# Odd 16-query blocks of the near tiles fetch their selected key rows by indirect DMA instead of one-hot products

## The chip, the cores and the metric

The kernel runs on one core of one Trainium2 chip. The metric is device time in microseconds (us). The median of three runs of the kernel before is 1866.38 us (1855.41 to 1870.06). The granted clock of TensorE has two levels, 1.2 and 2.4 GHz; the profile prints the mean over a stretch as a share of the higher one.

## What is computed

The program is a block of two feed-forward/attention units around a sparse attention. Only the sparse attention is touched. Cut from the reference:

```python
s_i = relu(einsum('bthd,bsd->bths', q_i, k_i))        # 4 index heads, B=2, L=1024
I   = einsum('bths,h->bts', s_i, idx_w)
I   = where(local, inf, I); I = where(causal, -inf, I)   # local: the last LW=64 positions
_, idx = top_k(I, 96)                                 # 64 local ones and 32 selected ones
key_c  = (c_kv @ W_uk)[bi, idx]
value  = (c_kv @ W_uv)[bi, idx]
kr_sel = (x @ W_kr)[bi, idx]
key_r  = _pope(kr_sel, angles_k)                      # angle by rank in the list
scores = (q_c . key_c + q_r . key_r) * scale          # 8 heads
out    = softmax(scores) @ value
```

Each query attends to its 64 local keys and to the 32 that the index scores select from the positions before those. For the selected ones the kernel has to bring together, for each query, 32 rows of a table of keys and values that are scattered over the sequence.

## The kernel before

There are 16 tiles of 128 queries, 8 of each batch. Eight phases (`PHASES`) take one far tile (numbers 4 to 7 of a batch) and one near tile (3, 2, 1, 0) each. A phase has 16 blocks of 16 queries (`PER`), 128 blocks in all (`NB`). In a phase the blocks alternate in pairs: two of the far tile, two of the near tile, and so on (`place`). Blocks are called by their number in the phase, 0 to 15: far ones are 0, 1, 4, 5, 8, 9, 12, 13 and near ones 2, 3, 6, 7, 10, 11, 14, 15.

**Two ways to the selected rows.** A far block gets its 16 x 32 rows by four indirect DMAs of 128 rows from `kv_rows` in HBM, issued by GpSimd (`pool_sel`, L736) into one of six buffers `G` (`GR`). Buffer d is issued again when the block that used it six gathers before has been mixed (`ob_done`). TensorE turns the four 128x128 pieces (L1112). I call the four DMAs of one block a burst. A near block is made by TensorE alone: for each chunk of 128 table rows and each of three bf16 parts of the table, one product of the table with a 128x512 one-hot matrix (L1118) that VectorE made (`dve_onehot`, L1806) from a list of indices that SyncE broadcasts to all partitions (`sp_near`). The number of chunks is the near tile's number, and one more in its second half or for tile 0 (`chunks`). By this the eight phases have 84, 60, 36, 24, 84, 60, 36, 24 one-hot products. A near block also turns its values back by four small transposes (L1149) and needs a wider copy on ScalarE (L1385, 384 columns instead of 256).

**The chain of a block.** keys (TensorE, L1112 or L1118) -> times angles (VectorE, L1814) -> scores (TensorE, L1131, L1134, L1137) -> minimum (VectorE, L1823) -> exponential (ScalarE, L1392) -> reciprocal (VectorE, L1828) -> scaling (ScalarE, L1398) -> turned (TensorE, L1146, L1149) -> copy (ScalarE, L1385) -> mixed with the values (TensorE, L1162, L1165). It crosses from TensorE to another engine three times before the last step and is laid out three blocks deep: in step i TensorE turns block i, makes the keys of block i+3, scores block i+2 and mixes block i. All engines run hand-written orders, with semaphores between them.

**Selection.** In between, TensorE and ScalarE make the index scores of the next phase (`INDEX`, L1099, L1363) and VectorE takes the best 32 of them in 11 steps a tile (`STEPS`, L1791, L1793, L1795). A far tile's list goes through TensorE and ScalarE into `IDX` (L1093, L1356), which the indirect DMAs read; a near tile's goes to HBM as f16 (`bidh`). The selection of phase q's tiles runs during phase q-1 and ends with block 9 of that phase.

Of the kernel before, what the change touches and what calls it, by code (L numbers as in the profile page):

```python
# [16 lines left out]
P = 128  # L17
# [59 lines left out]
def position(d):  # L77

    q, k = divmod(d, 8)
    return q * PER + 4 * (k // 2) + k % 2  # L80
# [48 lines left out]

ONEHOTS = onehots()  # L130
# [104 lines left out]
def build(nc, ins, const_ap, rot_ap, mask_ap, out):  # L235
# [10 lines left out]
    with ExitStack() as ctx:  # L246
# [58 lines left out]
        bidf = sb("bidf", [P, 2, NSEL])  # L305
        bidh = sb("bidh", [P, 2, NSEL], F16)
        near0 = sb("near0", [P, NSEL])
# [136 lines left out]
        ix_done, ix_out, sc_used, far_ready, near_ready, idx_ready = (sem(n) for n in ("ix_done", "ix_out", "sc_used", "far_ready", "near_ready", "idx_ready"))  # L444
# [266 lines left out]
        def pool_sel(pool):  # L711
            pool_rstd(pool, 3)
            pool.wait_ge(x_ready, 1)
            pool.wait_ge(xn_ready, NG * 2)
            pool.memset(KVS[:, :, ROWKV:], 1.0)
            pool.drain()
            pool.memset(KL[0:P // 2, :, :], 0.0)
            pool.memset(KL[P // 2:, :, 0:LW], 0.0)
            pool.drain()
            pool.memset(RT[P // 2:, :], 1.0)  # L720
            pool.wait_ge(mask_loaded, 16)
            pool.drain()
            pool.tensor_copy(maskb[:, :, :].rearrange("p v n -> p (v n)"), MASKF)
            pool.drain()
            pool.memset(spare[:, 10:11], 0.0).then_inc(padded, 1)
            pool.wait_ge(kv_stored, 16 * B)
            for q in range(PHASES):
                for k in range(8):
                    d = 8 * q + k
                    if d >= GR:  # L730
                        pool.wait_ge(ob_done, position(d - GR) + 1)
                    if k == 0:
                        pool.wait_ge(idx_ready, 3 * (q + 1))
                        pool.wait_ge(ix_out, IX_AT[2 * q, None, None] + 1)
                    for g in range(GB):
                        pool.indirect_dma_start(G[d % GR][:, g, :], None, kv_rows,  # L736
                                                bass.IndirectOffsetOnAxis(ap=IDX[:, q, k * GB + g:k * GB + g + 1], axis=0))\
                            .then_inc(gathered[d % GR], 16)
# [229 lines left out]
        def pe_sel(pe):  # L968
# [52 lines left out]
            pe_index(pe, INDEX[IX_AT[0, None, None]])  # L1021
# [62 lines left out]
        def pe_index(pe, unit):  # L1084
# [6 lines left out]
            if half is None:  # L1091
                pe.wait_ge(far_ready, s // 2 + 1)
                pe.transpose(o[0:NSEL, 0:P], bidf[:, s // 2 % 2, :], ident).then_inc(ix_done, 1)  # L1093
                return
# [7 lines left out]
        def pe_keys(pe, x):  # L1102
# [5 lines left out]
            if far:  # L1108
                d = 8 * q + k
# [29 lines left out]
        def pe_turned(pe, x):  # L1139
# [7 lines left out]
            if not far:  # L1147
# [5 lines left out]
        def pe_mixed(pe, x):  # L1153
# [9 lines left out]
            for g in range(GB):  # L1163
                rows = G[(8 * q + k) % GR][:, g, 2 * DR:ROWKV] if far else pts[:, 2 * P + g * DC:2 * P + (g + 1) * DC]
                m = pe.matmul(o[:, g * STRIP:(g + 1) * STRIP], rows, pts[:, P + g * STRIP:P + (g + 1) * STRIP],  # L1165
                              start=False, stop=True, skip_group_check=True)
# [106 lines left out]
        def act_sel(act):  # L1273
# [37 lines left out]
            act_index(act, INDEX[IX_AT[0, None, None]])  # L1311
# [34 lines left out]
        def act_index(act, unit):  # L1346
# [5 lines left out]
            if half is None:  # L1352
                q = s // 2
                src = o[0:NSEL, 0:P].rearrange("p (g t) -> p t g", t=4)
                for t in range(4):
                    m = act.activation(IDX[t * NSEL:(t + 1) * NSEL, q, :], src[:, t, :], ACT.Copy)  # L1356
# [21 lines left out]
        def act_turned(act, x):  # L1378

            far = place(x)[1]  # L1380
# [3 lines left out]
            n = 2 * P if far else 3 * P  # L1384
# [361 lines left out]
        def dve_select(dve, unit):  # L1746
# [17 lines left out]
            if step == "out":  # L1764
                f = bidf[:, q % 2, :]
                if s % 2 == 0:
                    if q >= 2:
                        dve.wait_ge(ix_done, IX_AT[s - 4, None, None] + 1)
                    dve.tensor_copy(f, bidx[:, :])
                    dve.drain()  # L1770
                    dve.tensor_scalar(f, f, float(tile // TB * L), None, ALU.add).then_inc(far_ready, 1)
# [4 lines left out]
                if tile % TB == 0:  # L1776
                    dve.tensor_copy(near0[:, :], bidx[:, :])
                    dve.drain()
                    dve.tensor_tensor(near0[:, :], near0[:, :], cst("keep"), ALU.mult)
                    dve.drain()  # L1780
                    dve.tensor_tensor(fh, near0[:, :], cst("fill"), ALU.add).then_inc(near_ready, 1)
                else:
                    dve.tensor_copy(fh, bidx[:, :]).then_inc(near_ready, 1)
# [13 lines left out]
        def dve_onehot(dve, x):  # L1797

            q, far, tile, k = place(x)
            if far:  # L1800
# [132 lines left out]
```

## Time and profile before

| | before |
|---|---|
| median of three runs | 1866.38 us |
| profiled execution | 1870.4 us, span of its instructions 1868.2 us |
| sparse loop, 128 blocks | 735.5 to 1302.2 us of the span, 566.7 us |
| TensorE busy in the loop | 460.3 us |
| VectorE, ScalarE, GpSimd busy in the loop | 347.8, 244.4, 222.6 us |
| granted TensorE clock, whole span | 0.865 |
| one-hot products in the program | 408 |
| bursts (gathered blocks) | 64, of which 6 before the loop |

The span is the time from the first to the last instruction of the program. Busy times are unions of an engine's instructions; matmuls overlap each other, so the busy time of TensorE is not its time at peak. A row of the chain or of the waits that says "remote" or "another core or an unknown queue" means, on this one-core program, that the semaphore which ended the wait was counted up at a moment when no recorded instruction had just ended. One that says "issue" is time for which the profile shows no releaser.

### The profile page before, as it was taken

What the parts mean: (1) busy time and instruction counts of PE and PEld (TensorE: products, weight loads), DVE (VectorE), ACT (ScalarE), POOL (GpSimd) and SP (SyncE); (2) the same over time, 40 slices, a digit from 0 to 9 for tenths busy, and PEclk for the clock granted to TensorE, in tenths of its full rate; (3) what the DMA queues carried; (4) which work ended last, traced back from release to release, by engine and by line L of the source; (5) the groups of instructions that cost most, each with busy time, mean ns of one, the idle gap of its engine ahead of it and who ended that gap; (6) DMA issues with size and microseconds to landing.
All of it is one profiled execution on the core that took longest, in us unless ns stands there. A gap on an engine that the chain in (4) does not pass through costs nothing.

```text
span 1868.2 us, 31801 instructions
## 1 busy us (share of the span) xinstructions
PE 1478.7 (79%) x10514; PEld 947.8 (51%) x10580; DVE 1243.9 (67%) x2571; ACT 995.2 (53%) x1800; POOL 443.9 (24%) x751
## 2 busy tenths in 40 slices
PE   3699997899958364878877888778469999779995
PEld 2355554577744112554544555456335455457774
DVE  3688885677784656676565675644367788467777
ACT  2266665588846343434444444334226666568884
POOL 4122222000010501343434343431412222200000
PEclk8699998799977557988887988888769999879998
DMA  5211100121112243111112111120221110011110
GB/s 148 74 48 44 43 30 2 58 68 67 56 35 65 68 92 85 49 32 50 56 43 57 29 52 52 32 63 17 89 83 47 49 46 30 2 58 68 67 56 23
DMA packets 63686, 99.68 MB, mean 53 GB/s; under 512 B 20012, under 2 KB 43508, under 8 KB 61495
## 3 DMA queue, kind: packets, MB, share of 16 engines
q1 hardware_dynamic: 53910, 80.42, 14.0%
q0 software_dynamic: 8192, 16.79, 3.5%
q8 instruction: 72, 1.18, 0.3%
q10 hardware_dynamic: 1456, 0.84, 0.2%
q14 instruction: 56, 0.45, 0.1%
HBM read 73.42 MB, written 10.69 MB: 45 GB/s over the span
## 4 chain that ended last, share of the span: by engine, by line
PE 53%; DVE 11%; issue 9%; ACT 9%; another core or an unknown queue 5%; DMA 5%; DVEq 4%; SPq 3%; ACTq 1%; POOL 0%; POOLq 0%
PE twin L964 9%; PE twin L954 6%; PE twin L811 6%; PE twin L789 5%; PE twin L758 4%; PE twin L1118 4%; ACT arena L1185 3%; DVEq L1750 3%; DMA ffn<-arena 3%; ACT experts L1260 2%; PE twin L763 2%; PE twin L1146 2%; PE twin L1134 2%; PE twin L1162 1%
## 5 line engine op out<-in xcount | busy, mean ns | idle before, releaser
L1185 ACT ACTIVATE arena<-twin 128x1024 f32<-128x1024 f32 x288 | 293.7, 1023 | 175.5 <-PE twin L789 175.3
L736 POOL DMA_INDIRECT arena<-kv_rows,IDX x256 | 248.1, 969 | 453.8 <-PE twin L1165 315.6
L1441 DVE TENSOR_REDUCE arena<-twin 128x8 f32<-128x1024 f32 (+1 forms) x160 | 195.3, 1225 | 80.8 <-PE twin L758 41.5
L1490 DVE TENSOR_TENSOR experts<-arena,experts 128x512 fp32r<-128x512 f32 x256 | 171.5, 689 | 71.1 <-ACT experts L1260 71.1
L1258 ACT ACTIVATE arena<-twin,bias 128x512 f32<-128x512 f32 x256 | 185.5, 725 | 46.1 <-PE twin L954 46.0
L954 PE MATMUL twin<-experts,experts 128*128 128x512 f32 x768 | 196.5, 402 | 7.6 <-ACT experts L1260 5.5
L758 PE MATMUL twin<-ffn,ffn 64*128 64x128 f32 (+3 forms) x1152 | 153.8, 349 | 47.7 <-DMA arena<-arena 26.7
L1431 DVE TENSOR_REDUCE arena<-twin 128x2 f32<-128x1024 f32 x128 | 153.1, 1222 | 51.8 <-PE twin L758 48.2
L1260 ACT ACTIVATE experts<-twin,bias 128x512 fp32r<-128x512 f32 x256 | 186.9, 730 | 0.0
L964 PE MATMUL twin<-experts,experts 128*128 128x512 f32 x768 | 182.3, 389 | 0.0
L1814 DVE TENSOR_TENSOR HN<-twin,RT 96x512 f32<-96x512 f32 x128 | 87.4, 683 | 138.2 <-remote 84.8
L699 POOL TENSOR_SCALAR_AFFINE_SELECT arena<-arena 128x256 f32<-128x256 f32 x256 | 99.6, 407 | 315.7 <-ACT arena L1185 315.7
L954 PEld LDWEIGHTS twin<-experts,experts 128*128 128x128 f32 x768 | 143.6, 192 | 54.7 <-ACT experts L1260 22.4
L789 PE MATMUL twin<-ffn,ffn 64*128 64x128 f32 (+3 forms) x960 | 145.7, 367 | 24.4 <-DMA ffn<-arena 20.5
L811 PE MATMUL twin<-arena 128*32 128x128 f32 (+3 forms) x1920 | 159.7, 433 | 2.6 <-POOL arena L699 1.5
L964 PEld LDWEIGHTS twin<-experts,experts 128*128 128x128 f32 x768 | 144.1, 188 | 30.5
L633 POOL TENSOR_TENSOR rstd<-vareps,neghalf 128x8 f32<-128x8 f32 x14 | 23.4, 1675 | 549.7 <-DVE vareps L1420 549.7
L1392 ACT ACTIVATE ATT<-twin,col 128x256 f32<-128x256 f32 x128 | 60.6, 473 | 142.6 <-DVE col L1823 107.4
L758 PEld LDWEIGHTS twin<-ffn,ffn 64*128 64x128 f32 x1152 | 96.4, 202 | 78.3 <-ACT arena L1185 30.8
L789 PEld LDWEIGHTS twin<-ffn,ffn 64*128 64x128 f32 x960 | 76.5, 188 | 115.0 <-issue 74.9
L1118 PE MATMUL twin<-XN,arena 128*128 128x512 bf16 x374 | 117.7, 461 | 8.5 <-issue 7.5
L1385 ACT ACTIVATE ATT<-twin 128x384 f32<-128x384 f32 (+1 forms) x128 | 55.6, 435 | 117.7 <-remote 106.7
(253 smaller groups left out, 2289.9 us busy)
## 6 DMA issues: line engine op xcount, KB each, us to landing
arena<-wt_rows SPq DMA_DIRECT2D x16, 1024.0 KB, 4.9
arena<-in_L_ffn_w SPq DMA_DIRECT2D x32, 256.0 KB, 5.2
ffn<-q_rows SPq DMA_DIRECT2D x64, 128.0 KB
ffn<-k_rows SPq DMA_DIRECT2D x64, 128.0 KB
XT<-idx_rows SPq DMA_DIRECT2D x16, 512.0 KB
q_rows<-ffn SPq DMA_DIRECT2D x8, 512.0 KB, 4.9
k_rows<-ffn SPq DMA_DIRECT2D x4, 1024.0 KB, 9.2
arena<-kv_rows,IDX POOLq DMA_INDIRECT x256
```

Of the source, the lines that this page charges most:

```text
L736: pool.indirect_dma_start(G[d % GR][:, g, :], None, kv_rows, bass.IndirectOffsetOnAxis(ap=IDX[:, q, k * GB + g:k * GB + g + 1], axis=0))\
L758: m = pe.matmul(bank[2 * slot + s][:, at * P:(at + blocks) * P], QB[buf][r, q * P:(q + 1) * P], KB[buf][r, k0 * P:(k0 + blocks) * P], star ...
L789: x = pe.matmul(bank[2 * slot + s][:, at * P:(at + 4 - p) * P], KB[buf][r, kc * P:(kc + 1) * P], QB[buf][r, (4 * g + p) * P:(4 * g + 4) * ...
L811: m = pe.matmul(bank[6][r:r + STRIP, p * P:], VS[buf][:, v:v + STRIP], PT[(UNITS * buf + u) % PT_RING][:, s, at * P:(at + 4 - p) * P], sta ...
L954: m = pe.matmul(bank[f][:, :], W1R[buf][w][:, f * P:(f + 1) * P], XR[x][:, tb * BANK:(tb + 1) * BANK], start=((w, x) == pairs[0]), stop=(( ...
L964: m = pe.matmul(bank[4 + k][:, :], W2R[buf][w][:, f, :], H1R[k][x][:, f, :], start=(f == 0 and (w, x) == pairs[0]), stop=(f == FC - 1 and ...
L1118: m = pe.matmul(o[:, :], TAB[part][:, 4 * b + c, :], OH[OH_AT[x][c] % OHR][:, :], start=(c == 0 and part == 0), stop=(c == n - 1 and part ...
L1185: act.activation(PT[(UNITS * buf + u) % PT_RING].rearrange("p s n -> p (s n)"), twin[2 * u % S_RING][:, :], ACT.Exp, scale=float(HD) ** -0 ...
L1258: act.activation(H1[tb % 2][:, f, :], bank[f][:, :], ACT.Gelu_apprx_tanh, bias=bias1[buf][:, f:f + 1])
L1260: act.activation(H1R[tb % 2][0][:, f, :], bank[f][:, :], ACT.Gelu_apprx_tanh, bias=bias1[buf][:, f:f + 1]).then_inc(gelu_done, 1)
L1441: dve.tensor_reduce(to, scores.rearrange("p (s t k) -> p s t k", s=2, t=to.shape[2]), AX_X, ALU.max).then_inc(max_done, 1)
L1490: dve.tensor_tensor(H1R[tb % 2][1][:, f, :], H1[tb % 2][:, f, :], H1R[tb % 2][0][:, f, :].bitcast(F32), ALU.subtract)\
```

## The change

The predicate `gathered_rows(i)` takes the place of "far": a block is gathered if it is far or if its number k in the tile is odd. So blocks 3, 7, 11 and 15 of each phase leave the one-hot way, and a phase has 12 bursts and 4 one-hot blocks. The ring of six buffers stays. The near tiles' lists must now also reach `IDX`: one more transposition on TensorE and four copies on ScalarE a phase, and two small VectorE operations.

```diff
+def gathered_rows(i):
+    q, far, tile, k = place(i)
+    return far or k % 2 == 1
...
-        if not far:
+        if not gathered_rows(i):
             units += [(i, c) for c in range(chunks(tile, k))]
...
-        units += [(base + 7, 2 * q, None, None)]
+        units += [(base + 7, 2 * q, None, None), (base + (14 if q else 7), 2 * q + 1, None, None)]
...
+GATHERED = [i for i in range(NB) if gathered_rows(i)]
+G_AT = {i: d for d, i in enumerate(GATHERED)}
...
-            for q in range(PHASES):
-                for k in range(8):
-                    d = 8 * q + k
-                    if d >= GR:
-                        pool.wait_ge(ob_done, position(d - GR) + 1)
-                    if k == 0:
-                        pool.wait_ge(idx_ready, 3 * (q + 1))
-                        pool.wait_ge(ix_out, IX_AT[2 * q, None, None] + 1)
+            lists = set()
+            for d, i in enumerate(GATHERED):
+                q, far, tile, k = place(i)
+                s = 2 * q + (0 if far else 1)
+                if d >= GR:
+                    pool.wait_ge(ob_done, GATHERED[d - GR] + 1)
+                if s not in lists:
+                    lists.add(s)
+                    pool.wait_ge(idx_ready, 3 * (s + 1))
+                    pool.wait_ge(ix_out, IX_AT[s, None, None] + 1)
...
-            pe_index(pe, INDEX[IX_AT[0, None, None]])
+            for s in range(2):
+                pe_index(pe, INDEX[IX_AT[s, None, None]])
...
-            if far:
-                d = 8 * q + k
+            if gathered_rows(x):
+                d = G_AT[x]
                 pe.wait_ge(gathered[d % GR], 16 * GB * (d // GR + 1))
...
-            n = 2 * P if far else 3 * P
+            n = 2 * P if gathered_rows(x) else 3 * P
...
-                dve.tensor_copy(fh, bidx[:, :]).then_inc(near_ready, 1)
+                dve.tensor_copy(fh, f).then_inc(near_ready, 1)
+                dve.drain()
+                dve.tensor_scalar(f, f, float(tile // TB * L), None, ALU.add).then_inc(list_ready, 1)
```

On TensorE, phase 0, from the step of block 1 to that of block 3. `twin` is PSUM, `XN` the one-hot matrix with the table in the arena, `const` the identity, `arena` in L1112 the gathered rows. Before, in phase 0:

```order
L1146 MATMUL twin<-const,ATT 128x128 x2
L1149 MATMUL twin<-const,HN 128x32 x4
L1118 MATMUL twin<-XN,arena 128x512 x9
L1131 MATMUL twin<-arena,ATT 128x128
L1134 MATMUL twin<-HN,ATT 32x128 x4
L1137 MATMUL twin<-maskb,ident_b 128x256
L1093 MATMUL twin<-const,bidf 32x128
L1162 MATMUL twin<-ATT,arena 32x128
L1165 MATMUL twin<-ATT 32x32 x4
L1146 MATMUL twin<-const,ATT 128x128 x2
L1118 MATMUL twin<-XN,arena 128x512 x9
```

The same place of the changed kernel, whose lines stand four further down (L1146 is L1150, L1118 is L1122, L1112 is L1116):

```order
L1150 MATMUL twin<-const,ATT 128x128 x2
L1122 MATMUL twin<-XN,arena 128x512 x9
L1135 MATMUL twin<-arena,ATT 128x128
L1138 MATMUL twin<-HN,ATT 32x128 x4
L1141 MATMUL twin<-maskb,ident_b 128x256
L1097 MATMUL twin<-const,bidf 32x128
L1166 MATMUL twin<-ATT,arena 32x128
L1169 MATMUL twin<-ATT,arena 32x32 x4
L1150 MATMUL twin<-const,ATT 128x128 x2
L1116 MATMUL twin<-const,arena 128x128 x4
```

Block 3 loses its four small transposes and mixes with gathered rows, and the nine products of block 7 are four transposes of gathered rows.

On GpSimd, the first DMAs of the whole loop, with what they wait for. Before:

```order
L736 DMA arena<-kv_rows,IDX 128x128 [waits ix_out,idx_ready,kv_stored]
L736 DMA arena<-kv_rows,IDX 128x128 x23
L736 DMA arena<-kv_rows,IDX 128x128 [waits ob_done]
L736 DMA arena<-kv_rows,IDX 128x128 x3
L736 DMA arena<-kv_rows,IDX 128x128 [waits ob_done]
```

And in the changed kernel, where L736 is L739:

```order
L739 DMA arena<-kv_rows,IDX 128x128 [waits ix_out,idx_ready,kv_stored]
L739 DMA arena<-kv_rows,IDX 128x128 x7
L739 DMA arena<-kv_rows,IDX 128x128 [waits ix_out,idx_ready]
L739 DMA arena<-kv_rows,IDX 128x128 x15
L739 DMA arena<-kv_rows,IDX 128x128 [waits ob_done]
```

Six bursts (24 DMAs) still go out before the loop, but the third of them now waits for the near tile's list, and from then on each of 90 bursts, not 58, waits for a block to be mixed.

## Rows read from the trace of the kernel before

**Rows 1.** The page's group of the indirect DMAs: count, busy us, mean ns, idle.

```profile
L736 POOL DMA_INDIRECT arena<-kv_rows,IDX x256 | 248.1, 969 | 453.8 <-PE twin L1165 315.6
```

**Rows 2.** Windows, one per phase 0 to 7: stretch, length, busy (count), clock, DMA.

```profile
735.50:809.65 74.15, 62.67 (x526) 38.31 (x529) 46.81 (x121) 30.78 (x85) 31.07 (x32) 0.91 0.16 44
809.65:881.75 72.10, 60.07 (x510) 37.69 (x514) 49.13 (x125) 32.98 (x91) 30.67 (x32) 0.88 0.16 45
881.75:953.95 72.20, 56.63 (x490) 37.15 (x495) 46.36 (x126) 32.19 (x94) 30.34 (x32) 0.82 0.19 52
953.95:1031.75 77.80, 59.35 (x484) 37.91 (x489) 47.11 (x118) 32.87 (x90) 30.38 (x32) 0.78 0.17 45
1254.35:1302.20 47.85, 41.84 (x421) 29.43 (x424) 21.45 (x57) 22.88 (x67) 7.55 (x8) 0.86 0.08 19
```

**Rows 3.** The chain that ended last, within the loop, by line.

```profile
by line: another core or an unknown queue 16.1%; issue 13.8%; PE twin L1118 12.9%; DVEq L1750 6.5%; PE twin L1146 5.5%; PE twin L1134 4.9%; PE twin L1162 4.6%; PE twin L1165 3.2%; PE twin L1131 3.2%; PE twin L1099 3.0%; PE twin L1137 3.0%; 
```

**Rows 4.** Waits from 738 to 1303: who, for whom, us, times, longest.

```profile
POOL arena L736 <- PE twin L1165: 315.6, 29, 87.3
ACT ATT L1385 <- remote: 106.7, 45, 4.6
DVE HN L1814 <- remote: 84.8, 38, 5.1
```

**Rows 5.** Timeline in and after a burst: start, length, engine, what, [idle before it].

```profile
1241.48 0.94 POOL L736 DMA_INDIRECT arena<-kv_rows,IDX  x1 [0.30 <-issue]
1242.81 0.66 PE L1112 MATMUL twin<-const,arena 128*128 128x128 f32 x4
1243.97 0.94 POOL L736 DMA_INDIRECT arena<-kv_rows,IDX  x1 [0.30 <-issue]
1246.63 0.49 ACT L1385 ACTIVATE ATT<-twin 128x384 f32<-128x384 f32 x1 [3.18 <-remote]
1246.70 0.69 DVE L1814 TENSOR_TENSOR HN<-twin,RT 96x512 f32<-96x512 f32 x1 [3.05 <-remote]
...
1276.38 0.60 PE L1112 MATMUL twin<-const,arena 128*128 128x128 f32 x4
1277.02 0.69 DVE L1814 TENSOR_TENSOR HN<-twin,RT 96x512 f32<-96x512 f32 x1 [0.17 <-PE twin L1112]
```

**Rows 6.** Windows of four blocks each in phase 7, columns as in rows 2.

```profile
1254.35:1272.50 18.15, 13.62 (x114) 9.32 (x115) 6.24 (x17) 6.53 (x20) 7.55 (x8) 0.71 0.19 47
1272.50:1284.00 11.50, 11.34 (x114) 7.81 (x115) 6.22 (x16) 5.75 (x17) 0.00 (x0) 0.87 0.01 2
1284.00:1294.15 10.15, 9.99 (x114) 7.28 (x115) 6.28 (x16) 6.15 (x19) 0.00 (x0) 1.00 0.01 2
```

**Rows 7.** Windows of a near pair and of a far pair in phase 7.

```profile
1278.45:1283.98 5.53, 5.37 (x61) 3.89 (x62) 2.86 (x8) 3.17 (x10) 0.00 (x0) 1.00 0.00 0
1283.98:1288.55 4.57, 4.57 (x54) 3.34 (x55) 3.38 (x9) 2.93 (x10) 0.00 (x0) 1.00 0.03 5
```

**Rows 8.** One line's durations (ns, min/median/max); timeline of five products at either clock.

```profile
L1118 PE MATMUL twin<-XN,arena x374: 379/379/635, 728.5 to 1294.7; 128*128 128x512 bf16 x187
...
1229.84 1.24 PE L1118 MATMUL twin<-XN,arena 128*128 128x512 bf16 x5 [0.16 <-issue]
824.31 2.34 PE L1118 MATMUL twin<-XN,arena 128*128 128x512 bf16 x5 [0.33 <-issue]
```

**Rows 9.** Group of the one-hot making in the loop, columns as in rows 1.

```profile
L1806 DVE TENSOR_SCALAR XN<-XT,const 128x512 bf16<-128x512 f16 x130 | 41.5, 362 | 0.0
```

**Rows 10.** TensorE's index-score products (L1099) in phase 0.

```profile
735.50:809.65 74.15, 5.91 (x24) 2.11 (x24) 0.91 0.16 44
```

**Rows 11.** Timeline before the loop, between bursts of the first six.

```profile
641.73 1.91 PE L1082 MATMUL twin<-arena,WQR 64*128 64x512 f32 x2
642.95 0.94 POOL L736 DMA_INDIRECT arena<-kv_rows,IDX  x1 [0.30 <-issue]
643.67 0.60 ACT L1322 ACTIVATE ATT<-twin 128x512 f32<-128x512 f32 x1 [0.62 <-PE twin L1082]
```

More of the change, by code:

```diff
@@ L442, in build @@
         q_placed = [sem(f"q_placed{i}") for i in range(2)]
[L444 removed]
+        ix_done, ix_out, sc_used, list_ready, near_ready, idx_ready = (sem(n) for n in ("ix_done", "ix_out", "sc_used", "list_ready", "near_ready", "idx_ready"))
         idx_stored, oh_ready = sem("idx_stored"), sem("oh_ready")
@@ L1091, in pe_index @@
             if half is None:
-                pe.wait_ge(far_ready, s // 2 + 1)
-                pe.transpose(o[0:NSEL, 0:P], bidf[:, s // 2 % 2, :], ident).then_inc(ix_done, 1)
+                pe.wait_ge(list_ready, s + 1)
+                pe.transpose(o[0:NSEL, 0:P], bidf[:, s % 4, :], ident).then_inc(ix_done, 1)
                 return
@@ L1146, in pe_turned @@
                 m = pe.transpose(bank[6][:, part * P:(part + 1) * P], PB[x % 3][:, part * P:(part + 1) * P], ident)
-            if not far:
+            if not gathered_rows(x):
                 for g in range(GB):
@@ L1163, in pe_mixed @@
             for g in range(GB):
-                rows = G[(8 * q + k) % GR][:, g, 2 * DR:ROWKV] if far else pts[:, 2 * P + g * DC:2 * P + (g + 1) * DC]
+                rows = G[G_AT[x] % GR][:, g, 2 * DR:ROWKV] if gathered_rows(x) else pts[:, 2 * P + g * DC:2 * P + (g + 1) * DC]
                 m = pe.matmul(o[:, g * STRIP:(g + 1) * STRIP], rows, pts[:, P + g * STRIP:P + (g + 1) * STRIP],
@@ L1310, in act_sel @@
                 act.activation(CQ[:, n // 2, (n % 2) * BANK:(n % 2 + 1) * BANK], bank[6 + n % 2][0:DCQ, :], ACT.Copy).then_inc(cq_ready, 1)
-            act_index(act, INDEX[IX_AT[0, None, None]])
+            for s in range(2):
+                act_index(act, INDEX[IX_AT[s, None, None]])
             for n in range(2 * B):
@@ L1378, in act_turned @@
         def act_turned(act, x):
-            far = place(x)[1]
             act.wait_ge(tp_done, x + 1)
@@ L1764, in dve_select @@
             if step == "out":
-                f = bidf[:, q % 2, :]
-                if s % 2 == 0:
[L1767 to L1771, printed above, removed]
+                f = bidf[:, s % 4, :]
+                if q >= 2:
+                    dve.wait_ge(ix_done, IX_AT[s - 4, None, None] + 1)
+                dve.tensor_copy(f, bidx[:, :])
+                dve.drain()
+                if tile % TB == 0:
+                    dve.tensor_tensor(f, f, cst("keep"), ALU.mult)
+                    dve.drain()
+                    dve.tensor_tensor(f, f, cst("fill"), ALU.add)
+                    dve.drain()
+                if s % 2 == 0:
+                    dve.tensor_scalar(f, f, float(tile // TB * L), None, ALU.add).then_inc(list_ready, 1)
                     return
@@ L1775, in dve_select @@
                     dve.wait_ge(idx_stored, 16 * (q - 1))
[L1776 to L1782, printed above, removed]
-                    dve.tensor_copy(fh, bidx[:, :]).then_inc(near_ready, 1)
+                dve.tensor_copy(fh, f).then_inc(near_ready, 1)
+                dve.drain()
+                dve.tensor_scalar(f, f, float(tile // TB * L), None, ALU.add).then_inc(list_ready, 1)
                 return
@@ L1799, in dve_onehot @@
             q, far, tile, k = place(x)
-            if far:
+            if gathered_rows(x):
                 return
```

17 lines of the change are left out of this document (6 added, 11 removed).

## The prediction, made before the changed kernel had run

> **What bounds the kernel now.** I read the page first, then windows cut at the phases, the chain of waits in the loop, the waits, and the timeline wherever these did not explain the time.
>
> The loop takes 566.7 of 1868.2 us. No engine is full in it: of phase 0's 74.15 us TensorE is busy 62.7, VectorE 46.8, ScalarE 30.8 and GpSimd 31.1 [rows 2]. The phases have 84, 60, 36 and 24 one-hot products and take 74.15, 72.10, 72.20 and 77.80 us [rows 2]. If TensorE's products were the limit, phase 3 would be the shortest; it is the longest. The largest share of the loop's chain is "another core or an unknown queue", 16.1%; the products (L1118) have 12.9% [rows 3]. The waits say the same: ScalarE's copy L1385 waited 106.7 us in 45 pieces and VectorE's L1814 84.8 us in 38 for something "remote" [rows 4].
>
> The timeline tells what this is. L1112 started at 1242.81 and was over at 1243.47, yet VectorE's L1814, which needs it, began at 1246.70; L1385 began at 1246.63. All this lies in and behind a burst, whose last DMA started at 1243.97. After the last burst of the program the same pair follows at once: L1112 from 1276.38 to 1276.98, L1814 at 1277.02 [rows 5]. So near a burst TensorE's results become visible some 3 us late, and every link of the block's chain that starts on TensorE waits for that.
>
> Phase 7 weighs it. Four blocks at its start (114 matmuls, 8 indirect DMAs) take 18.15 us; four blocks later on, with the same 114 matmuls, no burst beside them, take 10.15 us, and TensorE is then busy 9.99 of them at full clock [rows 6]. **The bursts are what the loop waits for; without them it is bound by TensorE.**
>
> **The change part by part.** The sum is made against the profiled execution, 1870.4 us, which is 4 us above the median.
>
> Added: 32 bursts of four indirect DMAs. One DMA takes 0.94 us and the next comes 0.30 later (1241.48 to 1243.97 is two steps of 1.245) [rows 5], so a burst holds GpSimd for 4 x 1.245 = 5.0 us. Twelve a phase are 60 us, under the 72 to 78 of a phase: GpSimd waited 315.6 us for TensorE [rows 1, 4] and does not become the bound by itself. What a burst costs the others is the term that decides. Bounds from rows:
> - In phase 7: (18.15 - 10.15) / 2 bursts = 4.0 us each. The next four blocks have no DMA, but take 11.50 and still carry the end of it: (18.15 + 11.50 - 2 x 10.15) / 2 = 4.7 us [rows 6]. This is the upper bound.
> - In a whole phase: 16 blocks of tile 0's kind cost 4 x 10.15 = 40.6 us. Five products take 1.24 us from the first's start to the last's end, and one alone is 0.379, so each next one costs (1.24 - 0.38) / 4 = 0.215 us at the higher clock, and about twice that at the lower [rows 8]. Index scores cost 5.9 us in phase 0 [rows 10]; I take 6 for each. Phase 3: (77.80 - 40.6 - 6) / 8 bursts = 3.9 us. Phase 2, 12 products more: (72.20 - 40.6 - 2.6 - 6) / 8 = 2.9. Phase 1, 36 more: (72.10 - 40.6 - 7.7 - 6) / 8 = 2.2. Phase 0, 60 more: (74.15 - 40.6 - 12.9 - 6) / 8 = 1.8 [rows 2]. The fewer products, the dearer the burst: TensorE works through products during the silence. The changed kernel has 42, 30, 18 and 12 products a phase, so it belongs at the dear end.
> - Below: before the loop a burst cost nothing. L1082 ended at 643.64 and ScalarE's L1322 began at 643.67, with indirect DMAs at 642.95 and in the row before [rows 11]. So the price is not a law, and 0 is the lower bound.
>
> I take 3.2 us, between the values of the phases with 36 and 24 products (2.9 and 3.9), on the low side because a third burst in four blocks often follows another directly and shares its tail: 32 x 3.2 = +102 us.
>
> Removed: half of the 408 products. In a tile with one chunk a near pair takes 5.53 us and a far pair 4.57 [rows 7]: 0.48 us for a block that changes sides, which already holds the four small transposes and the wider copy against the four large transposes. 32 x 0.48 = -15 us. Of the 204 removed products 32 x 3 = 96 are in the 0.48; the other 108 x 0.215 = 23 us are hidden today, since phases with 84 and 36 products differ by 2 us. I count them 0; if they were all on the path, -23. Half of VectorE's 136 one-hot makings (0.362 us each [rows 9]) is 25 us of an engine with 27 us idle in phase 0: nothing.
>
> Moved: the near list through TensorE, ScalarE and VectorE, a few operations of 0.2 to 0.4 us a phase. It is made at the step of block 10 and its first gather waits for block 11 to be mixed, so it is there in time. The first list is ready before the one place outside the loop where TensorE now waits for it. I count +1.
>
> The ring: six buffers used to reach 12 blocks ahead, now 8, and keys are made three blocks ahead of mixing. Five blocks of at least 2.3 us are 11 us; a burst and its landing behind another one take 10 to 12. In slow phases (4.6 us a block) this holds; at the end of phase 7 it may not. The 10 blocks that now run free of bursts shrink to 8; this is in the 32 x 3.2.
>
> Sum: 1870.4 + 102 - 15 + 1 = 1958, against the median 1955 (rounded).
>
> On whether a gather can hold up an engine at all, the Trainium skill speaks against my reading: "SBUF — State Buffer", section Who interferes with whom, says that DMA never contends with a compute engine. The trace does not agree, as the L1112/L1814 pair shows with 3 us against none. By the rule alone the sum would lose the term of 102 us.
>
> **The rivals.**
> - *Gathers are free, the products were on the path* (faster). The late posts would then have another cause in the same places, say the near blocks themselves. For it: L1118 has 12.9% of the chain in the loop, 73 us [rows 3]; half of that is 37 us, so 1866 - 37 = 1830. The Trainium skill's rule above leads here. Against it: near blocks without bursts (the second near pair of phase 7, 5.53 us) show no silence [rows 7], and the phase times don't follow the products. It decides if a burst costs under about 0.5 us.
> - *Absorbed* (no change). The third burst falls on the far pair, where VectorE has its selection to do anyway and 27 us a phase of room. Then a burst costs no more than it saves, about 0.5 to 0.8 us: 1855 to 1880.
> - *Dear bursts* (slower still). All at 4.0 to 4.7 us: 1866 + 128 - 14 = 1980, to 1866 + 150 - 14 = 2002. The clock would add to this: it is 0.91 in phase 0 and 0.78 in phase 3 [rows 2], where TensorE has fewer products and waits more. At 0.78 in all phases about 1/6 more of some 40 us of TensorE work a phase would run at the lower level, 6 us a phase on average at most, and up to 2020 in all.
>
> In a sentence of its own: the Trainium skill, "TensorE: Matmul & The Clock Gate", section Part 4: PE-mode transpose, says that transposes don't count as work for the clock; the change puts transposes where products were, and by that rule the last case would be likelier, while no run here separates the two.
>
> **How the numbers follow.** My forecast (a burst costs 2.2 to 4 us): 0.60, own range 1920 to 1980. Dear: 0.13, up to 2020. Between absorbed and forecast (1 to 2.2 us a burst, 1885 to 1920): 0.07. Absorbed: 0.10. Free: 0.10. The time of the likeliest is 1955. For 8 in 10 I leave out the free case and the last of the dear one: 1862 to 2005. This kernel's measurement can tell about 1% (19 us) from no change. Faster than 1848: 0.11; within 1%: 0.11; slower: 0.78.
>
> **What would show it.** Right: windows of a phase at 84 to 90 us in the changed kernel, "remote" waits of L1385 and L1814 (their lines moved) half as long again as 107 and 85 us, products about halved in busy time, and GpSimd busy 35 us or more longer in the program. Phases 2 and 3 should lose more than phase 0, which loses products that are many. Wrong: phases under 74 us with the same remote waits; a wait of TensorE for a gather to land (the ring too short), which would show as idle time ahead of the key transposes that a landing ends; or a start of the loop that moves from 735 us.

## The result, and the profile after

| | before | after |
|---|---|---|
| median | 1866.78 us (10 runs) | 1938.86 us (10 runs, 1933.41 to 1950.0) |
| ratio | | 1.040, 95% interval 1.0371 to 1.0428 |
| span of the profiled execution | 1868.2 us | 1931.0 us |
| sparse loop | 566.7 us | 633.55 us |
| TensorE / GpSimd busy in the loop | 460.3 / 222.6 us | 462.7 / 345.0 us |

The change costs 72 us by the medians. The profiled execution is 6 us under the median of the changed kernel and 4 us over that of the kernel before, so its spans are only 63 us apart. The page after, its engines (busy us, share, instructions) and the group that answers to [rows 1]:

```profile
PE 1475.3 (76%) x10320; PEld 950.1 (49%) x10384; DVE 1225.7 (63%) x2519; ACT 997.5 (52%) x1832; POOL 566.6 (29%) x879
...
L739 POOL DMA_INDIRECT arena<-kv_rows,IDX x384 | 370.7, 965 | 415.1 <-PE twin L1169 215.4
```

The windows of the phases, columns as in [rows 2], all eight:

```profile
731.40:810.75 79.35, 60.77 (x495) 38.31 (x500) 45.44 (x115) 33.27 (x95) 42.73 (x44) 0.81 0.19 51
810.75:893.35 82.60, 59.37 (x481) 37.08 (x483) 45.35 (x114) 32.75 (x94) 45.94 (x48) 0.84 0.19 52
893.35:971.45 78.10, 59.57 (x474) 40.31 (x479) 42.27 (x118) 31.95 (x96) 45.29 (x48) 0.73 0.23 62
971.45:1053.75 82.30, 61.44 (x474) 39.18 (x477) 47.66 (x117) 33.70 (x96) 46.34 (x48) 0.73 0.21 55
1053.75:1138.45 84.70, 61.84 (x495) 38.29 (x498) 47.90 (x121) 33.63 (x95) 46.46 (x48) 0.78 0.20 54
1138.45:1226.85 88.40, 61.43 (x481) 37.31 (x483) 45.26 (x115) 32.86 (x94) 46.50 (x48) 0.80 0.18 49
1226.85:1307.35 80.50, 55.05 (x457) 37.63 (x462) 35.60 (x103) 27.52 (x88) 45.32 (x48) 0.73 0.23 60
1307.35:1364.95 57.60, 43.25 (x409) 30.49 (x412) 20.29 (x54) 21.94 (x67) 26.40 (x28) 0.82 0.14 37
```

Phases 4 to 6 of the kernel before:

```profile
1031.75:1106.45 74.70, 63.91 (x533) 39.18 (x537) 50.03 (x130) 32.54 (x90) 31.33 (x32) 0.91 0.17 47
1106.45:1181.95 75.50, 62.59 (x510) 38.23 (x514) 49.17 (x125) 33.04 (x91) 30.58 (x32) 0.86 0.16 43
1181.95:1254.35 72.40, 53.22 (x474) 35.15 (x479) 37.77 (x107) 27.12 (x83) 30.62 (x32) 0.86 0.19 51
```

Every phase is longer. Against [rows 2] and these, phases 0 to 7 gain 5.2, 10.5, 5.9, 4.5, 10.0, 12.9, 8.1 and 9.8 us. Phases 4 to 6 have the same products as 0 to 2 and, but for one burst in phase 0, the same bursts, so the gains aren't set by these alone. TensorE has 31 fewer matmuls recorded in phase 0, but is granted 0.81 of its clock where it had 0.91, and its busy time in the whole loop does not fall.

The waits of the loop (who, for whom, us, times, longest) answer to [rows 4]; the last two are TensorE's at the index scores, behind the near list:

```profile
ACT ATT L1388 <- remote: 115.2, 56, 4.8
DVE HN L1817 <- remote: 108.2, 40, 9.5
DVE col L1826 <- remote: 74.2, 27, 4.3
POOL arena L739 <- remote: 53.2, 37, 2.5
PE twin L1103 <- ACT IDX L1360: 17.5, 3, 7.6
...
PE twin L1103 <- issue: 11.8, 4, 4.9
```

In the kernel before, the wait of VectorE's minimum for something remote was less than half as long:

```profile
DVE col L1823 <- remote: 33.8, 14, 4.4
```

The three remote waits of ScalarE and VectorE together went from 106.7 + 84.8 + 33.8 = 225 us to 115.2 + 108.2 + 74.2 = 298 us, with 90 bursts in the loop instead of 58. The head of the chain in the loop, by line, answers to [rows 3]:

```profile
by line: another core or an unknown queue 22.1%; issue 15.9%; PE twin L1122 7.8%; DVEq L1753 6.0%; PE twin L1150 4.9%; PE twin L1116 4.2%; PE twin L1166 4.0%; PE twin L1138 3.9%; PE twin L1103 3.5%; DVE col L1826 2.9%; PE twin L1169 2.8%; P
```

The late semaphores went from 16.1 to 22.1% of the chain (91 to 140 us); the one-hot products from 12.9 to 7.8%. The busy time of the products in the loop (window, length, TensorE's matmuls and weight loads), before and after:

```profile
735.50:1302.20 566.70, 114.02 (x361) 41.60 (x392) 0.86 0.16 44
```

```profile
731.40:1364.95 633.55, 65.37 (x164) 27.27 (x195) 0.78 0.20 53
```

### The profile page after: what moved, and what is told of

Same layout as the page of the kernel before. It is cut to its first block, busy times and chain, and to the rows that moved or that the text cites. A ratio compares the mean times of both kernels' runs of the same rounds, so it can differ in the third digit from the quotient of the medians.

```text
span 1931.0 us, 31519 instructions
## 1 busy us (share of the span) xinstructions
PE 1475.3 (76%) x10320; PEld 950.1 (49%) x10384; DVE 1225.7 (63%) x2519; ACT 997.5 (52%) x1832; POOL 566.6 (29%) x879
## 4 chain that ended last, share of the span: by engine, by line
PE 52%; DVE 12%; issue 9%; ACT 8%; another core or an unknown queue 7%; DMA 4%; DVEq 4%; SPq 2%; ACTq 1%; POOL 0%; POOLq 0%
PE twin L967 9%; PE twin L814 6%; PE twin L957 6%; PE twin L792 5%; PE twin L761 4%; ACT arena L1189 3%; PE twin L1122 3%; DVEq L1753 3%; DMA ffn<-arena 2%; ACT experts L1264 2%; PE twin L766 2%; PE twin L1150 2%; PE twin L1116 1%; PE twin L1103 1%
## 5 line engine op out<-in xcount | busy, mean ns | idle before, releaser
L739 POOL DMA_INDIRECT arena<-kv_rows,IDX x384 | 370.7, 965 | 415.1 <-PE twin L1169 215.4
L1817 DVE TENSOR_TENSOR HN<-twin,RT 96x512 f32<-96x512 f32 x128 | 87.3, 682 | 185.3 <-remote 108.2
L1166 PE MATMUL twin<-ATT,arena 128*32 128x128 f32 x256 | 61.3, 328 | 84.4 <-issue 67.0
L1388 ACT ACTIVATE ATT<-twin 128x256 f32<-128x256 f32 (+1 forms) x128 | 52.2, 408 | 133.4 <-remote 115.2
```

The lines of the kernel that those rows point to most:

```text
L739: pool.indirect_dma_start(G[d % GR][:, g, :], None, kv_rows, bass.IndirectOffsetOnAxis(ap=IDX[:, s % PHASES, k * GB + g:k * GB + g + 1], a ...
```

## The experiments

All ratios are to the kernel before, timed beside each (medians 1867.25 to 1868.41 us). "No bursts" means that only the six before the loop are left.

| kernel | us | ratio, 95% interval |
|---|---|---|
| e1: no bursts in the loop | 1747.6 | 0.934 (0.929, 0.938) |
| e5: plain DMAs in place of indirect ones | 1744.6 | 0.934 (0.932, 0.937) |
| e9: two DMAs at each block | 1759.0 | 0.942 (0.940, 0.944) |
| e11: three and one | 1768.6 | 0.949 (0.946, 0.952) |
| e12: four at every second block | 1805.2 | 0.967 (0.964, 0.969) |
| e2: the change without its 32 bursts | 1847.9 | 0.989 (0.985, 0.993) |
| e4: 64 bytes a row instead of 512 | 1867.7 | 1.000 (0.998, 1.002) |
| e10: the change, three DMAs at a block, list last | 1886.1 | 1.010 (1.008, 1.013) |
| e8: only the near lists | 1891.5 | 1.014 (1.011, 1.017) |
| e6: bursts released by another semaphore | 1896.6 | 1.016 (1.011, 1.020) |
| e3: only the 32 added bursts | 1925.8 | 1.029 (1.025, 1.034) |
| e7: the change, list behind the index scores | 1926.2 | 1.033 (1.030, 1.036) |

### What do the bursts cost?

**e1, no bursts in the loop.** The edit of the kernel before:

```diff
                     if d >= GR:
-                        pool.wait_ge(ob_done, position(d - GR) + 1)
+                        continue
...
-                pe.wait_ge(gathered[d % GR], 16 * GB * (d // GR + 1))
+                pe.wait_ge(gathered[d % GR], 16 * GB)
```

> The kernel before without the 58 bursts that are issued inside the loop; far blocks after the first six use the rows of the first six bursts again (the gathered rows are left out, all other work stays). My theory (a burst makes the results of TensorE visible late, and the loop waits for it, about 3.2 us a burst): 58 x 3.2 = 186 us less, about 1680 us, and the remote waits of L1385 and L1814 (107 and 85 us before) nearly gone. If the late posts have another cause in the same places (the near blocks themselves): 1830 to 1866 us, remote waits as before.

121 us went, 2.1 us for each of 58 bursts, not the 3.2 that I had expected. Its loop as one window and its phases 0, 1, 2, 3 and 7, columns as in [rows 2]:

```profile
732.50:1180.00 447.50, 418.67 (x3979) 272.17 (x3978) 343.23 (x904) 244.10 (x690) 0.00 (x0) 0.95 0.07 22
732.50:795.80 63.30, 60.06 (x533) 37.09 (x531) 48.19 (x126) 31.57 (x88) 0.00 (x0) 0.95 0.05 18
795.80:853.60 57.80, 53.47 (x516) 34.22 (x514) 47.14 (x121) 32.33 (x90) 0.00 (x0) 1.00 0.06 20
853.60:910.40 56.80, 51.50 (x495) 34.62 (x495) 44.90 (x125) 32.02 (x94) 0.00 (x0) 0.92 0.09 27
910.40:966.70 56.30, 52.50 (x488) 33.84 (x489) 46.51 (x119) 32.83 (x91) 0.00 (x0) 0.90 0.09 28
...
1141.40:1179.90 38.50, 37.34 (x424) 26.86 (x424) 21.53 (x56) 22.90 (x67) 0.00 (x0) 1.00 0.06 15
```

TensorE is busy 419 of 447.5 us. No remote wait is left in the loop; ScalarE's copy now waits for TensorE's recorded ends, and little:

```profile
ACT ATT L1385 <- PE twin L1149: 11.3, 27, 1.2
```

So "remote" in [rows 4] was the bursts. The kernel leaves out the rows that those would bring, nothing else. The windows also show where 3.2 came from. Phases 3 and 7 have the same 24 products, and without bursts they take 56.3 and 38.5 us: phase 7 selects nothing for a next phase (VectorE busy 21.5 against 46.5 us). That is 17.8 us where I had put 6. Phase 3 with its bursts is 77.8, so a burst cost (77.8 - 56.3) / 8 = 2.7 us, not 3.9. In the same way it was 1.9 in phase 2, 1.8 in phase 1 and 1.4 in phase 0, not 2.9, 2.2 and 1.8. Only in phase 7 was it (47.85 - 38.50) / 2 = 4.7, as the prediction's upper bound has it.

**e3, only the 32 added bursts.** They are issued in the places that the change gives them, into a spare buffer that nobody reads; each also waits until the added one before it has landed:

```diff
+            order = [i for i in range(NB) if place(i)[1] or place(i)[3] % 2 == 1]
+            for d, i in enumerate(order):
+                if d >= GR:
+                    pool.wait_ge(ob_done, order[d - GR] + 1)
...
+                    pool.indirect_dma_start((G[f % GR] if far else GX)[:, g, :], None, kv_rows,
```

> The other half alone: all one-hot products stay, and the 32 added bursts go out with the changed kernel's triggers into a buffer that nobody reads. My theory, with the prices by phase 1.8, 2.2, 2.9 and 3.9 us a burst: 86 us more than before, 1953. If the bursts are free and something else made the changed kernel slow (the near lists, the shorter ring, the clock): within 1% of 1866.

+57.4 us, 1.8 for each, and not the 86 expected. The three remote waits come to 265 us, against 298 in the changed kernel:

```profile
DVE HN L1823 <- remote: 99.9, 44, 5.2
...
ACT ATT L1394 <- remote: 89.5, 43, 4.1
DVE col L1832 <- remote: 76.0, 31, 5.0
```

**e2, the change without its 32 bursts.** The changed kernel with the 64 bursts of before; the odd near blocks take their rows from a buffer filled once:

```diff
-                    m = pe.transpose(o[:, g * P:(g + 1) * P], G[d % GR][:, g, :], ident)
+                    m = pe.transpose(o[:, g * P:(g + 1) * P], (G[d % GR] if far else GX)[:, g, :], ident)
```

> One half of the change alone: the odd near blocks lose their one-hot products, but no burst is added; they transpose and mix a seventh buffer with constant rows (so their selected rows are left out). My theory: 15 to 23 us less than before, 1844 to 1852. If gathers were free and the products on the path: 37 us less or more, 1830. If products are wholly hidden: 1866.

-20.6 us, in the range expected. But the number needs care: this kernel still makes the near lists, as the page shows by its 1832 instructions on ScalarE (the changed kernel has 1832 too, and e1, without near lists, 1800).

So it is removals and lists together, and what the lists cost comes next. It does give the price of the added bursts in place: it differs from the changed kernel by them (and by the ring, which reaches 12 blocks again), and the two are 72.1 + 20.6 = 93 us apart, 2.9 us a burst. In e3, with all 408 products still there, an added burst cost 1.8. The same four times can be read the other way: what the changed kernel has beyond the added bursts, removals and lists, is -20.6 us without them (e2) and 72.1 - 57.4 = +14.7 with them. The parts don't add up; some 35 us belong to both together.

### What do the lists cost?

**e8, only the lists.** The changed kernel, its lists made and read by nobody:

```diff
 def gathered_rows(i):
-    return far or k % 2 == 1
+    return far
```

> The kernel before with the changed kernel's near lists alone: made, turned, copied into IDX, read by nobody; 64 bursts, all one-hot products. Theory A: 15 to 29 us more than before (1882 to 1896). Theory B: within 8 us of before.

+24.3 us where the prediction had +1, and inside the 15 to 29 expected. Here is what I had not seen: the list is a unit in TensorE's and ScalarE's order of index work. At the step of block 10 TensorE transposes it into one of the two banks of the index scores, and ScalarE has to copy it away before the next unit but one may use the bank. ScalarE works in order, and the copies stand behind exponentials that wait for the block's own chain. The changed kernel, phase 5, timeline (start, length, engine, what, idle before):

```profile
1187.32 0.28 PE L1141 MATMUL twin<-maskb,ident_b 128*128 128x256 bf16 x1
...
1188.80 0.28 PE L1097 MATMUL twin<-const,bidf 128*32 128x128 f32 x1 [1.20 <-issue]
...
1196.21 0.42 DVE L1826 TENSOR_REDUCE col<-twin 128x1 f32<-128x256 f32 x1 [3.60 <-remote]
1196.67 0.47 ACT L1395 ACTIVATE ATT<-twin,col 128x256 f32<-128x256 f32 x1 [3.63 <-DVE col L1826]
...
1197.13 0.80 ACT L1360 ACTIVATE IDX<-twin 32x32 uint32<-32x32 f32 x4
...
1197.98 1.86 PE L1103 MATMUL twin<-arena 64*128 64x448 f32 x2 [7.65 <-ACT IDX L1360]
```

The transposition is 0.28 us, the copies 0.80, and TensorE stands for 7.65 us, because one late TensorE result (3.60 remote) holds VectorE, that holds ScalarE, and that holds the copies. TensorE's queue of index scores (L1103) and everything behind it waits. The late result is that of L1141: it ended at 1187.60, and VectorE's L1826, which needs it, began 8.6 us later. Two bursts stand one behind the other there, eight DMAs of GpSimd from 1184.59 on; the last ended at 1194.67, 1.5 us before the wait did. So results can be late by much more than 3 us, and the wait of the list is itself made of a late semaphore. What the lists would cost without the bursts, no run tells. The two rows of L1103 in the waits of the result add up to 17.5 + 11.8 = 29 us of this kind. In e8, with 58 bursts, they were 16 us:

```profile
PE twin L1109 <- issue: 9.4, 6, 2.9
...
PE twin L1109 <- ACT IDX L1366: 6.9, 2, 3.8
```

**e7, the list last.** The changed kernel with the list behind the index scores of its step:

```diff
-    return sorted(units, key=lambda u: u[0])
+    return sorted(units, key=lambda u: (u[0], u[2] is None))
```

> The changed kernel, with the near list's transposition moved behind the two index-score products of its step instead of ahead of them; nothing else. In the changed kernel six waits of TensorE (2.5 to 7.6 us, 29 us together) stand right behind that transposition, for ScalarE's four copies into IDX. Theory A (they are on the path and are the term that I put at 1 us): 20 to 29 us less than the changed kernel's 1939, so 1910 to 1919, and the six waits gone. Theory B (they only take the place of other waits, the bursts alone make the time): within 8 us of 1939.

12.6 us less than the changed kernel (1926.2 against 1938.9; the kernel before stood at 1867.3 and 1866.8 beside them), less than the 20 to 29 of theory A and more than the 8 of theory B. The wait did not go; it moved ahead of the transposition (L1097), which now finds its bank still in use by the scores:

```profile
PE twin L1097 <- ACT arena L1367: 19.7, 4, 8.7
...
PE twin L1097 <- issue: 12.4, 3, 5.1
```

So the place of the list in the order is worth 12.6 us, about half of the 24.3 of e8 if the two kernels can be compared; where the rest lies is open.

With that the removals can be estimated: removals and lists are -20.6 (e2), lists alone +24.3 (e8), so the removals are some -45 if the two add up. With the added bursts in place the same sum gives +14.7 - 24.3, some -10. These are differences, not runs of their own; if the lists cost e2 only the 12.6 us of its visible wait of this kind, the removals there are -33:

```profile
PE twin L1110 <- issue: 12.6, 6, 3.1
```

### What is it in a burst?

**e6, another semaphore.** GpSimd waits on ScalarE's semaphore instead of TensorE's, to see whether TensorE's posts are late because GpSimd waits on the same one:

```diff
-                        pool.wait_ge(ob_done, position(d - GR) + 1)
+                        pool.wait_ge(pts_ready, min(position(d - GR) + 3, NB))
```

> The kernel before, with GpSimd waiting for ScalarE's post pts_ready two blocks on, in place of TensorE's ob_done, ahead of each burst; nothing else is changed. If the late posts come from GpSimd and TensorE sharing the semaphore ob_done while a burst runs: the remote waits vanish and the time falls to some 1680 us. My theory, that the DMAs themselves do it: within 1% of 1866, remote waits as before.

28 us slower than before, outside the 1% expected, with the remote waits of ScalarE and VectorE still there (70.4 + 54.4 + 51.7 = 176 us, against 225). The shared semaphore is not the cause. GpSimd itself waited 22.3 us in 16 pieces for something remote before, and 53.2 us in 37 in the changed kernel; here, where it waits for a result of ScalarE, it has no such wait. In every other kernel here, too, the remote waits are of operations that need a result of TensorE. The bursts also come some two blocks later by this edit, and I can't say what of the 28 us is that.

**e5, plain DMAs.** The same number, size and places, contiguous rows, so that the selected rows are left out:

```diff
-                        pool.indirect_dma_start(G[d % GR][:, g, :], None, kv_rows,
-                                                bass.IndirectOffsetOnAxis(ap=IDX[:, q, k * GB + g:k * GB + g + 1], axis=0))\
+                        pool.dma_start(G[d % GR][:, g, :], kv_rows[(k * GB + g) * 8:(k * GB + g) * 8 + P])\
```

> The kernel before with plain DMAs from GpSimd's queue in place of the indirect ones: the same count, 128 rows of 512 bytes each into the same buffers at the same triggers, but from consecutive rows (so the selected rows are left out). If the silence belongs to GpSimd's queue or to the traffic: within 2% of 1866. If it belongs to the indirect form: 1747, as without bursts.

1744.6 us: as if there were no bursts at all, and no remote wait in the loop. Timeline of e5 in the first burst of its loop:

```profile
739.62 2.15 POOL L736 DMA_DIRECT2D arena<-kv_rows  x4 [0.78 <-PE twin L1164]
...
739.99 0.66 PE L1111 MATMUL twin<-const,arena 128*128 128x128 f32 x4
...
740.69 0.67 DVE L1813 TENSOR_TENSOR HN<-twin,RT 96x512 f32<-96x512 f32 x1
```

TensorE's key transposes end at 740.65 and VectorE starts at 740.69, in the middle of four transfers being issued. In [rows 5] the same pair was 3.2 us apart. The queue and its packets are the same by the profile (queue, kind, packets, MB, share; the line is the same before and in e5):

```profile
q0 software_dynamic: 8192, 16.79, 3.5%
```

But a plain DMA also keeps GpSimd busy for less, 126.4 us in the loop against 222.6.

**e4, short rows.** 64 bytes are gathered for each index instead of 512. By the edit they are the 64-byte piece of the table with the number of the row, so they come from its first eighth; the rest of each gathered row is a constant:

```diff
-                        pool.indirect_dma_start(G[d % GR][:, g, :], None, kv_rows,
+                        pool.indirect_dma_start(G[d % GR][:, g, 0:16], None, kv_rows.rearrange("r (a n) -> (r a) n", n=16),
```

> The kernel before with rows of 64 bytes instead of 512 in every indirect DMA (same number of DMAs and of rows, same triggers; most of each gathered row is left out and stays constant). If the traffic's bytes make the silence: 1750 to 1790. If the form and the number of the indirect DMAs do: 1850 to 1866.

No difference, 1.000 (0.998, 1.002), with as many packets and an eighth of the bytes:

```profile
q0 software_dynamic: 8192, 2.11, 1.3%
```

So it isn't the bytes (e4), and it isn't the number of transfers or the queue, which e5 has too. It is what sets the indirect form of 128 rows by a list apart: the list, and with it the longer work of GpSimd and the scattered addresses. Between these no run decides.

### Does it matter how they are spaced?

Three versions of the kernel before and one of e7 (e10) that issue the same indirect DMAs, with the waits placed otherwise.

**e12, four at every second block:**

```diff
+                    p, j = divmod(d - GR, 8)
-                        pool.wait_ge(ob_done, position(d - GR) + 1)
+                        pool.wait_ge(ob_done, PER * p + 2 * j + 1)
```

> The kernel before with whole bursts of four, but evenly released, one every second mixed block (the triggers of e9 and e11), in place of two bursts behind each far pair. With 2 + 2 this was 1759 us and with 3 + 1 1769 us, but both also had these even triggers. If cutting the burst brought the gain: 1830 to 1866. If keeping two bursts apart brought it: 1765 to 1790.

**e9, two at each block** (e11 is the same with `g == 3`, three and one):

```diff
+                        if d >= GR and g == 2:
+                            pool.wait_ge(ob_done, PER * p + 2 * j + 2)
```

> The kernel before with the same 58 bursts in the loop, but each cut in two: two DMAs are released by each mixed block instead of four by each far block. If a silence lasts from about 2 us after the first to 1.5 us behind the last DMA and the pipeline can hide 1 to 2 us of it: half of the 121 us that leaving all bursts out gained, 1800 to 1820 us. If each DMA costs its share wherever it stands: 1866.

> As the spread kernel before (e9), but cut three and one instead of two and two. In the trace the silence begins about 2.1 us after a burst's start, when its third DMA starts. If it is three in a row that begin it: 1800 to 1830. If only all four do, or if the cost goes by DMAs: 1759 to 1775.

The loop of e9 as one window:

```profile
733.50:1186.50 453.00, 414.67 (x3978) 269.44 (x3977) 344.06 (x904) 244.23 (x689) 225.38 (x232) 0.97 0.21 56
```

All have 232 indirect DMAs in the loop, and GpSimd is busy for 225 us in e9, 223 before. Before, two bursts follow within two blocks and then two blocks have none: 1867. Whole bursts evenly: 1805, -62 us. Three and one: 1769. Two and two: 1759, -108 us, 11 us over no bursts. Of what was expected only e11 came in (1759 to 1775, for the case that only four in a row do it, or that each DMA costs its share). e12 lies between its two ranges, so both things count: keeping bursts apart gave 62 us and cutting them 46 more. e9 is 41 us better than the best that I had expected of it. Of the remote waits of ScalarE's copy, 106.7 us before, e12, e11 and e9 keep:

```profile
ACT ATT L1386 <- remote: 42.5, 24, 3.5
```

```profile
ACT ATT L1388 <- remote: 14.7, 8, 3.0
```

```profile
ACT ATT L1388 <- remote: 6.5, 5, 1.5
```

The timeline of e9 with two pairs of DMAs:

```profile
739.84 0.94 POOL L739 DMA_INDIRECT arena<-kv_rows,IDX  x1 [0.94 <-PE twin L1168]
...
740.02 0.66 PE L1115 MATMUL twin<-const,arena 128*128 128x128 f32 x4
...
740.73 0.67 DVE L1817 TENSOR_TENSOR HN<-twin,RT 96x512 f32<-96x512 f32 x1
...
741.09 0.94 POOL L739 DMA_INDIRECT arena<-kv_rows,IDX  x1 [0.30 <-issue]
...
742.97 0.98 POOL L739 DMA_INDIRECT arena<-kv_rows,IDX  x1 [0.95 <-PE twin L1168]
```

Beside a pair the transposes (until 740.68) are followed by VectorE at 740.73. The five remote waits that ScalarE's copy still has in e9 are at most 1.5 us long. The lateness of 3 us and more builds up in a row of four, and most where such rows follow each other.

**e10, the change with this.** e7 with three DMAs at each block, which spreads 12 bursts over 16 blocks:

```diff
+                n = 4 * (d - GR)
-                    pool.wait_ge(ob_done, GATHERED[d - GR] + 1)
+                    pool.wait_ge(ob_done, n // 3 + 2)
+                    if d >= GR and g and (n + g) // 3 > (n + g - 1) // 3:
+                        pool.wait_ge(ob_done, (n + g) // 3 + 2)
```

> The changed kernel with the list moved (as in e7) and its DMAs spread: three are released by each mixed block, in place of four by each gathered block (12 bursts a phase are 48 DMAs for 16 blocks). If gathers cost next to nothing once they are spread, the removed products (15 to 21 us) show: 1738 to 1750, faster than the spread kernel before (1759). If three in a row, or six in two quick blocks, already make TensorE's posts late for long: 1780 to 1850, slower than it.

1886.1 us, 40 less than e7, but 127 more than e9, and outside both ranges. Three in a row, cheap in e11, are dear here, where there are three at every block; whether by their number (360 in the loop for 232) or their spacing isn't shown. Its waits:

```profile
DVE HN L1820 <- remote: 79.2, 34, 4.9
ACT ATT L1391 <- remote: 71.0, 38, 4.3
```

With three at a block much of the lateness is back. Per DMA, against e1: 11.5 us / 232 = 0.05 us at two a block, 57.6 / 232 = 0.25 in even fours, 120 / 232 = 0.52 as before. With the number equal, the cost follows from how closely they are issued.

**e9 leaves nothing out of what the reference computes and is faster than both kernels**, 5.8% under the one before.

## Why the prediction was right, and where not

- **"The bursts are what the loop waits for; without them it is bound by TensorE": held.** e1 takes them away and 121 us go, every remote wait with them; TensorE is then busy 94% of the loop.
- **The price of a burst, 3.2 us, +102: a little high at best.** The 32 bursts cost 93 us in the changed kernel (after against e2), 2.9 each, but 57 us beside all products (e3), 1.8 each. The reason given, "the fewer products, the dearer the burst", holds by the runs: 1.8 us with 408 products (e3), 2.9 with 204; and by e1 1.4, 1.8, 1.9 and 2.7 in the phases with 84, 60, 36 and 24.
- **The prices by phase (3.9, 2.9, 2.2, 1.8) were all too high.** The step that failed is "I take 6 for each" phase, laid on four blocks of phase 7: what the other phases have beyond phase 7 is also the selection, 17.8 us in phase 3. The row that could have warned was there: VectorE busy 47 us in phase 3 and 21.5 in phase 7 [rows 2].
- **Removed, -15: too small, as far as the differences tell.** Without the added bursts it is -33 to -45, though e2 itself landed in its range, by luck: the lists, that were in it, took some of the gain back. The step that failed there is "the other 108 x 0.215 = 23 us are hidden today ... I count them 0": 15 + 23 = 38 lies in that span. Beside the added bursts the removals are worth some -10, and by that most of those products are hidden after all. I read the 0 from phases 0 and 2, which differ by 2 us with 48 products between them. But there the dearer bursts of phase 2 stood against the products of phase 0; the two cancelled. Without bursts (e1) phase 0 takes 63.3 us and phase 2 takes 56.8, 6.5 apart.
- **Moved, +1: the worst term,** +24.3 in e8. I counted the list's operations (0.3 and 0.8 us, right) and asked whether the gathers would get it in time (they did). I didn't ask who stands behind it: TensorE's in-order queue waits for ScalarE's in-order queue, which waits for the block's chain.
- **The ring and GpSimd: held.** No wait of TensorE ahead of the key transposes of the loop (L1116) is ended by a landing: it has three, 2.9 us together, put down to "issue". And GpSimd is busy 345 of 633 us. My sign "35 us or more" for GpSimd was no test: 128 DMAs of 0.95 us are 122, as measured (345.0 - 222.6).
- **The sum** came near, 88 us predicted against 72, and that is luck in part, because its errors nearly cancel. Counted with the products gone first they are -9 in the bursts, some -30 in the removals, +23 in the lists; with the bursts added first, some -45, +5 and +23. The mechanism was right; the sizes were not, the lists' by any count, and the prediction had no term for what the parts do to each other.
- **The lower bound, 0.** [rows 11] shows a single DMA beside a result in time. The trace bears it out more broadly: 24 follow each other 1.2 to 2 us apart from 618.8 us on, and between 600 and 735 us no wait is put down to "remote".
- **The signs.** Phases of 84 to 90 us: only two of eight, most were 78 to 83. Remote waits "half as long again": 8% and 28% on the two lines named, but 120% on the third (L1826); together 32%. Products about halved: 114.0 to 65.4 us. "Phases 2 and 3 should lose more than phase 0": they lost 5.9 and 4.5 against 5.2, and phase 1 lost 10.5. The list's waits lie in these lengths too; why the phases rank so is open. The loop starts at 731.4 us instead of 735.5, by the prediction a sign of being wrong; e1 and e9, which don't have the change, start theirs at 732.5 and 733.5, so it says little.
- **The rivals.** *Gathers are free* fell with e1 and e3. *Absorbed* fell too, as even the 1.8 us of e3 is over its 0.5 to 0.8. *Dear bursts* fell with 2.9 us a burst; its "up to 2020" doesn't follow from its own terms, as 2002 and 8 x 6 us are 2050. Its clock part was seen: the loop's mean is 0.78 against 0.86, and TensorE is busy 2 us longer with 204 products less, so some of what the removal freed went there (in e3, with all products at 0.83, it is busy 496.6 us). In e9, with the same work as before and less waiting, it is 0.97: here the clock went with the waits.
- The Trainium skill's rule in "SBUF — State Buffer", section Who interferes with whom, that DMA never contends with a compute engine, was no guide to the price of a gather: 232 indirect DMAs cost 121 us as they were placed, plain ones nothing (e5). The prediction says that the trace does not agree with it; that is more than the trace shows. The section is about ports of the memory, and the instructions themselves are hardly slower beside a burst (L1112 0.66 us against 0.60 in [rows 5]); what is late is the moment at which their end is seen.

## What to carry to other kernels

Where a one-core kernel shows "remote" waits that no instruction's end explains, look what GpSimd does at that moment, as it was late semaphores here. Before adding indirect DMAs beside a latency-bound chain spread those that are there: two by two here gave 108 us, with not one instruction less. When a small operation is moved into an in-order queue, price it by what its consumer's engine is waiting for, not by its own length. Take a baseline for a price per event from a stretch that has all the other work, not from the quietest one. And when parts of a change are priced one by one, time one of them both with and without the others: here the added bursts were 57 or 93 us by that.

## What the runs showed of the hardware

- Four indirect DMAs of 128 rows in a row from GpSimd, 1.245 us apart, make the results of TensorE visible some 3 us late [rows 5]; two such rows one behind the other, 8.6 us late (L1141 and L1826 of the changed kernel). In pairs ScalarE's copy keeps five such waits of at most 1.5 us, and GpSimd 14 of at most 1.4 (e9). Why, no run here shows.
- Only results of TensorE were late: GpSimd's own remote waits, 22.3 us, are gone where it waits for ScalarE (e6).
- Plain DMAs from GpSimd do nothing of the kind, and issue in 0.54 us each (2.15 for four) against 0.94 with 0.30 between.
- The bytes for an index don't matter here: 64 or 512 of them, 1867.7 and 1867.5 us.
- Before the loop 24 such DMAs in a row delay nothing that the profile calls remote. What is different there stays open.
